# Moving the output weights' requests, the spare rows' fill and one matmul in the run-in

## What was changed

SyncE requests the four lots of output weights in slot 0 of batch -1, in place of ScalarE in slot 1. The two fills move from slot 0 to slot 1, behind the transpose of c of batch 1 and the load of c of batch 2. The spare rows are written by one transfer from 48 partitions (rows 848 to 895 of each expert, 2 KB each, from the second part of the key weights) in place of eight transfers of 42 partitions with 256 bytes a row; the waits on the semaphore go from 144 to 32. On TensorE the output weights' `total_of_lot` in slot 0 of batch 0 stands behind the queries in place of ahead of them.

```diff
+                def load_wo(l):
+                    n = LOTS[l][1]
+                    sp.dma_start(raw(l), wo[n * 512:(n + 1) * 512, :].rearrange(
+                        "(h p) n -> p h n", p=128)).then_inc(d_w[O0], 16)
                 def fill_tables():
...
-                    pads = CP - CAP
-                    for c in range(2 * NC):
-                        sp.dma_start(rows_d.rearrange("(e r) n -> r e n", r=CP)[CAP:CP, :, c * 128:(c + 1) * 128],
-                                     ident[0:pads, None, :].broadcast_to([pads, E, 128])).then_inc(d_sent, 16)
+                    pads = -(-(CP - CAP) // 16) * 16
+                    sp.wait_ge(w_lo, NC * rank(SPLIT, K0))
+                    sp.dma_start(rows_d.rearrange("(e r) n -> r e n", r=CP)[CP - pads:CP, :, :],
+                                 part(K0, 1)[0:pads, 0:2, :].rearrange("p c n -> p (c n)")[:, None, :].broadcast_to(
+                                     [pads, E, 2 * HID])).then_inc(d_sent, 16)
...
                         if g == 0 and isinstance(b, int) and b == -1:
                             load_c(1)
                             sp.dma_start(gate[:, :, :], gateT).then_inc(d_gate, 16)
-                            sp.wait_ge(s_const, 1)
-                            fill_tables()
+                            for l in ALL_O:
+                                load_wo(l)
...
+                        if g == 1 and isinstance(b, int) and b == -1:
+                            sp.wait_ge(s_const, 1)
+                            fill_tables()
...
-                sp.wait_ge(d_sent, 16 * (2 * NC + 1))
+                sp.wait_ge(d_sent, 32)
...
                         for l in at_slot(TOTALS, b, g):
-                            total_of_lot(l)
+                            if l < O0:
+                                total_of_lot(l)
                         if live(far[0]):
                             queries(*far, par if g == 0 else 1 - par)
+                        for l in at_slot(TOTALS, b, g):
+                            if l == O0:
+                                total_of_lot(l)
...
-                        if isinstance(b, int) and b == -1 and g == 1:
-                            for l in ALL_O:
-                                load_wo(l)
...
-                            pool.wait_ge(d_sent, 16 * (2 * NC + 1))
+                            pool.wait_ge(d_sent, 32)
```

More of the change, by code:

```diff
@@ L944, in head_of_lot @@
                                              scale=w_s[:, scale_of(l):scale_of(l) + 1]).then_inc(w_hi, 1)
[L946 to L950, removed]
                 HEADS = {(-1, 0): (V0,), (-1, 1): (Q0 + 1,), (-1, 2): (Q0 + 2,), (-1, 3): (Q0 + 3,)}
```

## The computation

```python
x = x + attn(layernorm(x), ctx)      # x, ctx: (64, 128, 512)
#   q = rms_norm(xn @ Wq), k = rms_norm(ctx @ Wk), v = ctx @ Wv; 16 heads of 128 on 4 kv heads
#   out = softmax(q k^T / sqrt(128)) v @ Wo        Wq (512, 2048), Wk, Wv (512, 512), Wo (2048, 512)
x = x + moe(layernorm(x))            # 12 experts, top 2, at most 854 tokens each
#   h = silu((xs @ w1.T) * (xs @ w3.T)) @ w2.T, weighted and added back at the tokens' rows
```

## Baseline

| what | before |
|---|---|
| time, median of 3 runs | 2370.84 us (2370.76 to 2371.79) |
| the profiled execution: time, span | 2370.17 us, 2368.4 us |
| granted TensorE clock, mean over the span | 0.966 |
| busy share: PE, DVE, ACT, POOL | 95%, 79%, 75%, 50% |
| PE busy in 20-us windows from 0 us: first seven | 0.39, 10.01, 11.34, 15.97, 16.20, 15.24, 20.00 us |
| the spare rows' eight requests on SP's queue | from 22.34 us, 8.75 us together |
| the output weights' requests on ACT's queue | from 40.40 us to 42.81 us |
| DMA share in 42.5 to 50 us and in 50 to 55 us | 1.01, 1.10 |

### Profiler output for the unedited kernel

One profiled execution on the slowest core, in us unless ns is written; L12 is line 12 of the kernel. 1 busy time (PEld: TensorE's weight loads), 2 busy tenths in 40 slices (PEclk: granted clock), 3 DMA queues, 4 the chain that ended last, 5 costly groups with the idle time before them and its releaser, 6 DMA issues. The chain is left out here.

```text
span 2368.4 us, 54516 instructions
## 1 busy us (share of the span) xinstructions
PE 2249.1 (95%) x13206; PEld 1149.1 (49%) x13206; DVE 1868.6 (79%) x5363; ACT 1773.7 (75%) x6911; POOL 1181.4 (50%) x1983
## 2 busy tenths in 40 slices
PE   3799999999999999999999999999999999949995
PEld 1345555555555555555555555555555555425552
DVE  5778888888888888888888888888888888746663
ACT  5878888888888888888878888888878887625552
POOL 4335555544455555554555555454545555325555
PEclk8999999999999999999999999999999999978776
DMA  8478766767766767777666667666666667569987
GB/s 243 96 150 154 153 147 151 157 149 155 152 142 148 152 146 154 152 154 155 147 143 148 147 146 152 142 148 143 139 139 143 138 142 144 112 200 212 211 147 89
DMA packets 896187, 357.76 MB, mean 151 GB/s; under 512 B 833314, under 2 KB 833570, under 8 KB 896128
## 3 DMA queue, kind: packets, MB, share of 16 engines
q1 hardware_dynamic: 866000, 301.37, 60.8%
q0 software_dynamic: 26432, 48.36, 9.3%
q10 hardware_dynamic: 3696, 7.34, 0.9%
HBM read 89.37 MB, written 73.60 MB: 69 GB/s over the span
## 5 line engine op out<-in xcount | busy, mean ns | idle before, releaser
L767 PE MATMUL pb<-wo,o 128*128 128x512 f16 x3072 | 706.2, 379 | 14.9 <-DVE o L1033 14.9
L906 ACT ACTIVATE work<-pb,small 128x128 f32<-128x128 f32 x1024 | 455.3, 454 | 181.6 <-DVE small L1096 180.6
L1371 POOL TENSOR_TENSOR small<-small 128x4 f32<-128x4 f32 (+1 forms) x584 | 485.8, 835 | 53.9 <-POOL small L1442 13.4
L767 PEld LDWEIGHTS pb<-wo,o 128*128 128x128 f16 x3072 | 290.4, 98 | 350.8 <-DVE o L1033 17.8
L1442 POOL TENSOR_TENSOR small<-small 128x4 f32<-128x4 f32 x256 | 84.2, 329 | 728.7 <-ACT junk_q L887 723.1
L698 PE MATMUL pb<-wq,xT 128*128 128x512 f16 x1536 | 356.9, 383 | 0.9 <-DVE q L1084 0.9
L698 PE MATMUL pb<-wq,wkv_raw 128*128 128x512 f16 x1536 | 352.4, 379 | 0.3 <-DVE q L1084 0.3
L1084 DVE SCALAR_TENSOR_TENSOR q<-pb,small,q 128x128 f16<-128x128 f32 x1024 | 288.1, 343 | 72.4 <-ACT q L896 67.9
L896 ACT ACTIVATE q<-pb,small 128x128 f16<-128x128 f32 x1024 | 291.1, 366 | 7.5 <-DMA qT<-q 7.5
L887 ACT ACTIVATE junk_q<-pb 128x128 bf16<-128x128 f32 x1024 | 273.4, 305 | 7.1 <-PE pb L698 7.1
L1028 DVE TENSOR_TENSOR p<-work,p 128x512 f16<-128x512 f32 x256 | 175.1, 684 | 93.8 <-ACT p L914 90.3
(11 more groups left out here) (156 smaller groups left out, 3560.6 us busy)
## 6 DMA issues: line engine op xcount, KB each, us to landing
work<-x SPq DMA_DIRECT2D x128, 256.0 KB, 3.4
work<-c SPq DMA_DIRECT2D x64, 256.0 KB, 4.1
out<-work SPq DMA_DIRECT2D x64, 256.0 KB, 3.8
wq_raw<-expert_rows SPq DMA_DIRECT2D x12, 512.0 KB, 5.4
xg<-expert_rows SPq DMA_DIRECT2D x12, 512.0 KB, 5.3
wq_raw<-expert_rows SPq DMA_DIRECT2D x6, 768.0 KB, 8.0
xg<-expert_rows SPq DMA_DIRECT2D x6, 768.0 KB, 7.8
wo_raw<-wo ACTq DMA_DIRECT2D x4, 1024.0 KB, 9.4
```

What stands on the lines that cost most here:

```text
L767: mm = nc.tensor.matmul(WO_B[:, :], o16[:, HPG * a + h, :], part(O0 + g, b_)[:, h, :], start=(g == 0 and h == 0 and n == 0), stop=(g == NG ...
L906: ex = nc.scalar.activation(probs[:, cols], S_B[:, cols], ACT.Exp, bias=nmax[:, h:h + 1], scale=esc, accum_out=psums[:, h:h + 1])
L1371: return nc.gpsimd.tensor_tensor(out_, in_, neghalf[:, 0:n], ALU.pow)
```

## A guess before measuring

The run-in was taken to be bound by waits for small results and transfers, worst behind the output weights, with TensorE gapless from about 120 us. Terms of 4.3 or 4.8, 0.6 and 0.7 gave 5.0 to 6.1, say 5.8: 2365.0 us (2362.0 to 2368.3).

## Measured

New time over old: 0.9978, so close to no change.

The changed kernel took 2366.88 us (median of 14 executions, 2361.48 to 2368.94), the kernel before 2370.73 us (14 executions, 2367.16 to 2372.92). The ratio is 0.9978 with a 95% interval of 0.9971 to 0.9985, which is 3.6 to 6.9 us of 2371 us; the two medians alone lie 3.85 us apart. The profiled execution of the changed kernel is the longest of its 14, at 2368.94 us (span 2367.2 us), so the two spans alone, 2367.2 against 2368.4 us, show only 1.2 us. The run-in has to be looked at in itself.

What follows compares the result with a forecast made beforehand.

Steps and rivals of the forecast that it cites:

- Kept to the end: From about 120 us TensorE is busy without a gap, so a microsecond gained in the run-in stays gained to the end.
- faster by over 0.2% (under 2366.1): Whole kernel: a time under 2366.1 us, given a chance of 0.66, against 0.30 for within 0.2% and 0.04 for slower.
- The 4 MB in by about 34 us: Run-in: the output weights, requested at about 22 us, land by about 34 us, where before the spare rows were filled.
- The transposes: Batch 0 in the run-in: the transpose of k lands 4.3 us sooner, 3.1 us in place of 7.4.
- ScalarE's issuing, counted at 0.6 us: Run-in: ScalarE loses 1.34 us of issuing; 0.6 us counted, since VectorE's next piece waits for a total instead.
- The place of the total, counted at 0.7 us: TensorE no longer idles 3.78 us ahead of the queries; 0.7 us counted, as next scores need VectorE's maxima and ScalarE's exponentials.
- The fill: Run-in: the spare rows' fill, now one transfer from about 37 us, should be over before the transposes.
- the 4.8 us of ScalarE's wait for q: Run-in, batch 0: ScalarE's split of q starts some 4.8 us sooner.
- The way to the other side: Early 4 MB delay last query weights and batch 1's c, undoing the transposes' gain and 1 us more: 2372 us; slower 0.04.

## Review

### Why the prediction was right, and which terms were off

**What set the outcome.** The change made the kernel faster because the 4 MB of output weights are requested in 21.5 to 25.9 us in place of 40.4 to 42.8 us, so that the transposes of q and k, on which the first scores hang, no longer wait behind them. With this part alone the run-in was 6.23 us shorter and the ratio 0.9983 (0.9975 to 0.9992); with the whole change the run-in was 5.75 us shorter and the ratio 0.9978 (0.9971 to 0.9985). Requested late, with all the rest of the change in place, they left the kernel slower than before, at 1.0022 (1.0013 to 1.0032).

Below, mark A is the matmul of the value weights' total, mark B the first scores of batch 0, mark C the first output projection from which TensorE works without a gap; the run-in is A to C, 100.69 us before.

**Kept to the end.** The prediction said that what is gained in the run-in stays gained, since TensorE works without a gap from about 120 us. The measured 3.6 to 6.9 us hold the 5.75 us of the run-in, and from mark C to the last output projection of the attention five of eight kernels took the same 1962.53 to 1962.71 us. It is not exact: three took 1964.24 to 1965.41 us, the changed kernel among them, and with the early request alone the time fell by 1.9 to 5.9 us where the run-in fell by 6.23 us. The range of 2362.0 to 2368.3 us around the forecast of 2365.0 us held the measured 2366.88 us. The likeliest case was "faster by over 0.2% (under 2366.1)": the time of 2366.88 us lies above that bound, while the ratio of 0.9978 is faster by 0.22%, and its interval of 0.15 to 0.29% has the bound inside. So faster is shown, and by over 0.2% is not.

**The 4 MB in by about 34 us.** Requested in 23.81 to 25.89 us, they kept the DMA engines full until 35 us; the slowest lot landed 13.2 us after its request, so by 39.1 us at the latest, in an execution that had started 2.18 us late. That was soon enough: the transpose of q was requested at 49.20 us.

**The transposes.** The largest term, 4.3 us from k's transpose landing in 3.1 in place of 7.4 us, was measured as it was counted. From q's request to the first scores the time fell from 8.96 us (48.19 to 57.15) to 4.61 us (49.20 to 53.81), 4.35 us. The Trainium skill, "DMA: Bandwidth & Descriptors", section "Issuing engines are not separate DMA queues", says that transfers started by different engines run on the same 16 DMA engines and interleave. By that rule, moving the requests from ScalarE's to SyncE's queue at the same time should free no more than the time of issuing, and the trace agrees: with that done alone the kernel took 1.0001 of the time before and the first scores started 37.26 us behind mark A, against 37.16 us.

**ScalarE's issuing, counted at 0.6 us.** The transposes' requests did come 0.79 us sooner behind the last query total once ScalarE no longer issued. But this counts only together with the early request: with SyncE issuing at the old time the run-in changed by 0.03 us. So it is no gain of its own, where the sum had it as one.

**The place of the total, counted at 0.7 us: the step that missed.** The prediction held that TensorE, no longer idle ahead of the output weights' total once it stands behind the queries, would save 0.7 us. The total runs behind mark B, so only B to C can show it: 63.30 us in the changed kernel and 63.05 us with the total put back ahead; with the old fills, 63.03 us with it behind and 63.15 us with it ahead. Over all eight kernels B to C lies between 62.64 and 63.53 us, whatever the order. TensorE gains 2.66 us on the second scores, runs them at the lower clock (1.44 in place of 0.83 us; the granted clock of 63 to 67 us was 0.50, 1.2 of 2.4 GHz) and then waits for the transpose of p. When that transpose is requested hangs on VectorE, which takes the maxima of the first scores behind its squares of the output weights: 11.88 us after the first scores with the total behind, 11.91 us with it ahead. The term is zero within what these single traces resolve, about 1 us: A to B alone, in the four kernels with the early request, goes from 31.31 to 32.49 us.

**The fill: a second step that missed.** The prediction held that the fill, one transfer from about 37 us, would be over before the transposes. It was requested at 39.72 us and took 10.0 us to land, to 49.72 us, while q's transpose was requested at 49.20 us; the overlap did no harm. The DMA engines were full from 40 to 45 us at only 145 GB/s, where the output weights had moved at 370 to 388 GB/s. What the prediction did not see is that the new fill alone makes the kernel slower, at 1.0023 (1.0014 to 1.0032): the fill then runs into the weights' requests, which held ScalarE until 47.89 us in place of 42.81 us. With the weights early the fill's form is worth nothing that can be told: put back, it made the run-in 0.58 us longer with the total behind the queries (95.52 against 94.94 us) and 0.74 us shorter with it ahead (94.46 against 95.20 us).

**What stood in the sum besides.** The prediction's three terms give 5.6 us (4.3 + 0.6 + 0.7), or 6.1 us with the 4.8 us of ScalarE's wait for q in place of the 4.3; its 5.0 leaves ScalarE's issuing out, and its 5.8 us is a choice in between. That the run-in came out at 5.75 us is luck in part: from mark A to the last query total the changed kernel took 22.84 us against 23.22, 0.38 us less, which no term had. Adding up, 0.38 + 0.79 + 4.35 + 0.23 (B to C) = 5.75 us. The 0.38 and the 0.23 us are within the scatter of the traces: the one stretch goes from 22.55 to 23.74 us over the eight kernels, the other from 62.64 to 63.53 us.

**The way to the other side.** The prediction's worst case had the early 4 MB collide with the last query weights and the load of c for batch 1. It did not come: in the four kernels with the early request the last query total lay 22.55 (the early request alone), 22.84 (the whole change), 23.37 and 23.74 us behind mark A, against 23.22 us before.

### What to carry to other kernels

A large load that isn't needed for long belongs in a stretch in which no engine waits for a transfer, not at the moment at which the engine that issues it comes by: here 4 MB in the way of two 256 KB transposes cost 4.35 us, and which engine issued them made no difference to the time. Take each part of such a change alone: one part carried all of the gain, one was worth nothing, and one made the kernel slower when the first wasn't there. Reordering an engine that waits in turn for others (here TensorE) moves the wait and not the end, unless what it waits for next is already there; here that was the transpose of p, whose time VectorE set.

### What the runs showed of the hardware

A request can last as long as a transfer. The issue of four 1 MB loads took SyncE 2.08 us with no fill ahead of them and 9.98 us behind the 1.15 MB fill, and then held up the next transpose's request for 8.25 us; on ScalarE four such requests, 2.41 us before (40.40 to 42.81), lasted 6.64 us (41.25 to 47.89) and held its arithmetic for 5.58 us. So a median landing time, counted from the request, hides the wait that stands in the request of the transfer behind it.

A full DMA share is not a full rate. In 40 to 45 us of the kernel after, with the fills of the token table (pieces of 56 bytes) and of the spare rows (2 KB) and a load of c under way, the share was 1.05 at 145 GB/s; in 30 to 35 us the weights' loads had 1.04 at 388 GB/s.
